# Norm scales of the linear attention: from GpSimd, group by group, to VectorE and ScalarE in three pieces

### What is the reference?

```python
# L1: linear attention; k_prime, q_prime >= 0, LN over the 128 features
qh, kh, vh = (split_heads(LN(t @ w, gamma, beta)) for t, w in ((q, wq), (k, wk), (v, wv)))
q_prime = relu(qh) + 1e-6
k_prime = (relu(kh) + 1e-6) * em
kv  = einsum('bhnd,bhne->bhde', k_prime, vh * em)
z   = 1 / (einsum('bhnd,bhd->bhn', q_prime, k_prime.sum(-2)) + 1e-6)
att = einsum('bhnd,bhde,bhn->bhne', q_prime, kv, z)
x   = x + tanh(g_xattn[1]) * LN(att.reshape(bsz, -1, 128) @ dense_w + dense_b)
# L1: expert layer, its input is the normed x
tokens = (x - mean(x)) / sqrt(var(x) + 1e-5)
logits = tokens @ Wr + br                        # 8 experts
```

### What was edited?

The statistics of the new x become scales in three pieces: groups 0 to 4, groups 5 and 6, and group 7. VectorE computes the variances of a piece, ScalarE takes the square root, VectorE the reciprocal; GpSimd does none of it any more. The rows are written later: groups 0 and 1 in step 8, group 2 in step 9, groups 3 to 6 in step 10 ahead of the last `add_x`, and group 7 at the end. In ScalarE's list the first square root opens step 8, the second follows the last step, and the third stands between the copies of groups 6 and 7. Each group's logits have a place of their own in the two banks, TensorE no longer waits for them to be read, and VectorE reads them in two operations at the end, one for the even and one for the odd groups.

```diff
     scr_ready, attT_out, y_ready = sem("scr_ready"), sem("attT_out"), sem("y_ready")
     ybn_done, ysmall, root_y, rsy_ready, y_out, y_gamma, y_beta, x_new, stats_new = (
         sem("ybn_done"), sem("ysmall"), sem("root_y"), sem("rsy_ready"), sem("y_out"), sem("y_gamma"), sem("y_beta"), sem("x_new"), sem("stats_new"))
-    new_part, new_ready, rows_ready, rowsT_ready, rowsT_out, logit_ready, logit_out = sem("new_part"), sem("new_ready"), sem("rows_ready"), sem("rowsT_ready"), sem("rowsT_out"), sem("logit_ready"), sem("logit_out")
-    last_part = sem("last_part")
+    moment_part, deviation, new_root, new_ready, rows_ready, rowsT_ready, rowsT_out, logit_ready, logit_out = sem("moment_part"), sem("deviation"), sem("new_root"), sem("new_ready"), sem("rows_ready"), sem("rowsT_ready"), sem("rowsT_out"), sem("logit_ready"), sem("logit_out")
     L, B4 = core.lin, BLOCK
     ROUNDS = NB // B4
     A, KV, K, V, Q, X, Y = core.bankA, core.bankS[0], core.bankS[1][:, 0:512], core.bankS[1][:, 512:1024], core.bankT[0], core.bankT[1], core.bankO
...
     every = lambda a: a[:].rearrange("p (o d) -> p o d", o=1).to_broadcast([P, B4, D])
     here = lambda r: 0 <= r < ROUNDS
     STEPS = range(-1, ROUNDS + 3)
-    LOGITS, TURNED = [Q[:, 0:BLOCK * E], X[:, 0:BLOCK * E]], [K, V]
+    PIECES = (range(0, 5 * B4), range(5 * B4, 7 * B4), range(7 * B4, NB))
+    of_piece = lambda k: slice(PIECES[k][0], PIECES[k][-1] + 1)
+    LOGITS, TURNED = [tile_of((Q, X)[q % 2], q // 2, BLOCK * E) for q in range(ROUNDS)], [K, V]
 
     with nc.Block() as block:
         @block.sync
...
                 wait(dve, k_beta, r + 1)
                 nc.vector.tensor_scalar(L.k[:], L.k[:], 0.0, EPS_K, ALU.max, ALU.add).then_inc(k_ready, 1)
 
-            def new_row(n):
-                wait(dve, new_ready, n // 4 + 1)
-                nc.vector.tensor_scalar(tile_of(core.xn_all, n, RW)[:, 0:D], tile_of(core.x, n), tile_of(core.mean, n, 1), tile_of(core.rstd, n, 1),
-                                        ALU.subtract, ALU.mult).then_inc(rows_ready, 1)
-
-            def last_moments():
-                dve.wait_ge(stats_new, ROUNDS)
-                four = slice(NB - BLOCK, NB)
-                moments(nc, dve, last_part, 0, core.stats[:, (NB - BLOCK) * 6:], core.mean[:, four], core.var[:, four], core.half_sum[:, four], core.half_gap[:, four])
-                nc.vector.tensor_scalar(core.var[:, four], core.var[:, four], EPS, None, ALU.add).then_inc(last_part, 1)
-
-            def logits_out(q):
-                wait(dve, logit_ready, q + 1)
-                nc.vector.tensor_tensor(tile_of(core.logits, q, BLOCK * E).rearrange("p (j e) -> p j e", e=E),
-                                        LOGITS[q % 2].rearrange("p (j e) -> p j e", e=E),
-                                        nr.router_bias[:].rearrange("p (o e) -> p o e", o=1).to_broadcast([P, BLOCK, E]), ALU.add).then_inc(logit_out, 1)
+            def variances(k):
+                wait(dve, stats_new, PIECES[k][-1] // B4 + 1)
+                wait(dve, xn_ready, ROUNDS)
+                c = of_piece(k)
+                moments(nc, dve, moment_part, 3 * k, core.stats[:, c.start * 6:c.stop * 6], core.mean[:, c], core.var[:, c], core.half_sum[:, c], core.half_gap[:, c])
+                nc.vector.tensor_scalar(core.rstd[:, c], core.var[:, c], EPS, None, ALU.add).then_inc(deviation, 1)
+
+            def scales(k):
+                wait(dve, new_root, k + 1)
+                nc.vector.reciprocal(core.rstd[:, of_piece(k)], core.root[:, of_piece(k)]).then_inc(new_ready, 1)
+
+            def new_rows(first, past):
+                for n in range(first, past):
+                    wait(dve, new_ready, [k for k in range(3) if n in PIECES[k]][0] + 1)
+                    nc.vector.tensor_scalar(tile_of(core.xn_all, n, RW)[:, 0:D], tile_of(core.x, n), tile_of(core.mean, n, 1), tile_of(core.rstd, n, 1),
+                                            ALU.subtract, ALU.mult).then_inc(rows_ready, 1)
+
+            def logits_out(odd):
+                wait(dve, logit_ready, ROUNDS - 1 + odd)
+                nc.vector.tensor_tensor(core.logits[:].rearrange("p (q x j e) -> p q x j e", x=2, j=BLOCK, e=E)[:, :, odd],
+                                        (Q, X)[odd][:, 0:ROUNDS // 2 * BLOCK * E].rearrange("p (q j e) -> p q j e", j=BLOCK, e=E),
+                                        nr.router_bias[:].rearrange("p (o u e) -> p o u e", o=1, u=1).to_broadcast([P, ROUNDS // 2, BLOCK, E]), ALU.add).then_inc(logit_out, 1)
 
             constants()
             late_constants()
...
                     divide(t - 1)
                 if here(t):
                     rectify_k(t)
+                if t == ROUNDS + 2:
+                    scales(1)
+                    new_rows(3 * B4, 7 * B4)
                 if here(t - 3):
                     add_x(t - 3)
                 if here(t - 2):
                     stats_y(t - 2)
                 if here(t):
                     mix_kv(t)
-                if here(t - 5):
-                    for n in range((t - 5) * B4, (t - 4) * B4):
-                        new_row(n)
-            last_moments()
-            for n in range(NB - 2 * B4, NB - B4):
-                new_row(n)
+                if t == ROUNDS - 1:
+                    variances(0)
+                if t == ROUNDS:
+                    scales(0)
+                    new_rows(0, 2 * B4)
+                if t == ROUNDS + 1:
+                    variances(1)
+                    new_rows(2 * B4, 3 * B4)
+            variances(2)
+            scales(2)
+            new_rows(7 * B4, NB)
             logits_out(0)
-            for n in range(NB - B4, NB):
-                new_row(n)
-            for q in range(1, ROUNDS):
-                logits_out(q)
+            logits_out(1)
 
         @block.gpsimd
         def _(pool):
...
                 wait(pool, ybn_done, r + 1)
                 wait(pool, root_y, r)
                 spread(L.stat_y[:], L.sum4[:], L.gap4[:], L.power_y[:], ysmall, r * 5)
-
-            def new_scales(g):
-                wait(pool, stats_new, g + 1)
-                st = core.stats[:, g * 24:(g + 1) * 24].rearrange("p (n c) -> p n c", c=6)
-                mean, var, gap, rstd = (t[:, 4 * g:4 * g + 4] for t in (core.mean, core.var, core.half_gap, core.rstd))
-                nc.gpsimd.tensor_tensor(gap, st[:, :, 1], st[:, :, 4], ALU.subtract).then_inc(new_part, 1)
-                nc.gpsimd.tensor_tensor(mean, st[:, :, 1], st[:, :, 4], ALU.add).then_inc(new_part, 1)
-                nc.gpsimd.tensor_tensor(var, st[:, :, 2], st[:, :, 5], ALU.add).then_inc(new_part, 1)
-                wait(pool, new_part, 8 * g + 2)
-                nc.gpsimd.tensor_tensor(gap, gap, gap, ALU.mult).then_inc(new_part, 1)
-                nc.gpsimd.tensor_scalar(mean, mean, 0.5, None, ALU.mult).then_inc(new_part, 1)
-                wait(pool, new_part, 8 * g + 5)
-                nc.gpsimd.tensor_scalar(gap, gap, 0.25 * D, None, ALU.mult).then_inc(new_part, 1)
-                wait(pool, new_part, 8 * g + 6)
-                nc.gpsimd.tensor_tensor(var, var, gap, ALU.add).then_inc(new_part, 1)
-                wait(pool, new_part, 8 * g + 7)
-                nc.gpsimd.tensor_scalar(var, var, 1.0 / D, EPS, ALU.mult, ALU.add).then_inc(new_part, 1)
-                wait(pool, new_part, 8 * g + 8)
-                nc.gpsimd.tensor_tensor(rstd, var, core.minus_half[:], ALU.pow).then_inc(new_ready, 1)
-
-            def last_power():
-                pool.wait_ge(last_part, 4)
-                four = slice(NB - BLOCK, NB)
-                nc.gpsimd.tensor_tensor(core.rstd[:, four], core.var[:, four], core.minus_half[:], ALU.pow).then_inc(new_ready, 1)
 
             nc.gpsimd.memset(L.bd4[:], 0.0).then_inc(wide, 1)
             nc.gpsimd.memset(L.eps[:], EPS_LN1).then_inc(wide, 1)
...
                     eps_q(t)
                 if here(t - 2):
                     small_y(t - 2)
-                if here(t - 4):
-                    new_scales(t - 4)
-            last_power()
 
         @block.scalar
         def _(act):
...
                 wait(act, logit_ready, q - 1)
                 nc.scalar.activation(L.rowsT[q % 2][:], TURNED[q % 2], ACT.Copy).then_inc(rowsT_out, 1)
 
+            def deviations(k):
+                wait(act, deviation, k + 1)
+                nc.scalar.activation(core.root[:, of_piece(k)], core.rstd[:, of_piece(k)], ACT.Sqrt).then_inc(new_root, 1)
+
             for t in STEPS:
+                if t == ROUNDS:
+                    deviations(0)
                 if here(t):
                     square_q(t)
                 if here(t - 3):
...
                 if t == ROUNDS + 1:
                     keep_rows(0)
                     keep_rows(1)
-            for q in range(2, ROUNDS):
+            deviations(1)
+            for q in range(2, ROUNDS - 1):
                 keep_rows(q)
+            deviations(2)
+            keep_rows(ROUNDS - 1)
 
         @block.tensor
         def _(pe):
...
 
```

(3 more changed lines are left out.)

### What does the profiler show before the change?

One profiled execution on the slowest core, in us unless ns is written; L12 is line 12 of the kernel. 1 busy time (PEld: TensorE's weight loads), 2 busy tenths in 40 slices (PEclk: granted clock), 3 DMA queues, 4 the chain that ended last, 5 costly groups with the idle time before them and its releaser, 6 DMA issues. The chain is left out here.

```text
span 1573.0 us, 39978 instructions
## 1 busy us (share of the span) xinstructions
PE 1218.2 (77%) x14170; PEld 994.2 (63%) x14170; DVE 1005.6 (64%) x2426; ACT 783.8 (50%) x2250; POOL 685.4 (44%) x1065
## 2 busy tenths in 40 slices
PE   3999996947998077750666999994199499999788
PEld 3788875637998066650554888874099266666556
DVE  6788875324665757731344888973055599999733
ACT  2555542314665056420442555541076399999842
POOL 3233421772544036736565576532545644433100
PEclk9999996977999579955785999995599599999989
DMA  7620000112221420001324000000131200000001
GB/s 243 227 63 13 13 2 5 51 51 60 73 71 49 121 87 21 1 0 46 96 78 153 26 21 13 11 3 16 52 121 56 63 17 24 10 12 8 2 14 41
DMA packets 82355, 79.83 MB, mean 51 GB/s; under 512 B 11632, under 2 KB 75120, under 8 KB 80368
## 3 DMA queue, kind: packets, MB, share of 16 engines
q1 hardware_dynamic: 73200, 58.86, 12.1%
q0 software_dynamic: 8960, 18.43, 3.5%
HBM read 46.71 MB, written 30.55 MB: 49 GB/s over the span
## 5 line engine op out<-in xcount | busy, mean ns | idle before, releaser
L427 ACT ACTIVATE big<-bankS 128x1024 f32<-128x1024 f32 x128 | 131.1, 1024 | 182.3 <-PE bankS L503 182.3
L1749 POOL DMA_INDIRECT outputs<-big,places x152 | 146.8, 966 | 159.9 <-DVE big L1782 147.8
L1799 ACT ACTIVATE key_on<-bankS,b 128x128 f32<-128x128 f32 x528 | 153.0, 368 | 85.5 <-PE bankS L1817 84.7
L1762 DVE COPY big<-w_big 128x512 f32 (+1 forms) x152 | 60.5, 398 | 200.1 <-PEq L1679 84.8
L210 DVE TENSOR_REDUCE xnT<-bankS 128x8 f32<-128x1024 f32 x128 | 156.4, 1222 | 27.6 <-PE bankS L496 27.3
L496 PE MATMUL bankS<-kz,two 32*128 32x256 f32 x1024 | 150.0, 411 | 8.5 <-ACT two L456 5.9
L1671 POOL DMA_INDIRECT rows_in<-key_neg,slots x128 | 123.6, 965 | 70.2 <-issue 37.8
L838 ACT ACTIVATE big<-big,top 128x128 f32<-128x128 f32 x512 | 152.8, 388 | 2.6 <-DVE top L690 2.6
L1817 PE MATMUL bankS<-key_on,big 128*128 128x128 f32 x1056 | 151.1, 285 | 3.7 <-issue 2.2
L1811 PE MATMUL bankT<-ident,big 128*128 128x128 f32 x152 | 43.4, 290 | 136.6 <-DMA big<-rows_in 135.9
L503 PE MATMUL bankS<-two 32*128 32x256 f32 x1024 | 146.2, 403 | 1.1 <-ACT big L427 1.1
(11 more groups left out here) (349 smaller groups left out, 3213.3 us busy)
## 6 DMA issues: line engine op xcount, KB each, us to landing
big<-rows_in SPq DMA_DIRECT2D x38, 258.0 KB, 2.8
rows_in<-key_neg SPq DMA_DIRECT2D x5, 1548.0 KB, 7.3
ctxT<-in_ctxT SPq DMA_DIRECT2D x96, 64.0 KB, 1.7
w_big<-in_w SPq DMA_DIRECT2D x2, 2304.0 KB, 14.0
big<-outputs SPq DMA_DIRECT2D x8, 512.0 KB, 4.1
back<-outputs SPq DMA_DIRECT2D x16, 256.0 KB, 3.4
w_big<-in_w SPq DMA_DIRECT2D x2, 2048.0 KB, 10.7
outputs<-big,places POOLq DMA_INDIRECT x152
```

Of the source, the lines that this page charges most:

```text
L427: nc.scalar.activation(B.probsT[n % 2][:, pair * 1024:(pair + 1) * 1024], ST[:], ACT.Exp).then_inc(expd, 1)
L1749: nc.gpsimd.indirect_dma_start(core.outputs, bass.IndirectOffsetOnAxis(ap=core.places[:, t:t + 1], axis=0), X.y[:, t % 8 * D:(t % 8 + 1) * ...
L1799: last = nc.scalar.activation(X.hT[t.in8 % 4][:, k * P:(k + 1) * P], S[t.slot][:, k * P:(k + 1) * P], w.act, bias=w.b1[:, bass.ds(e * C + ...
```

### What were the times without the change?

| | |
|---|---|
| time, median of 3 runs | 1578.99 us (1574.9 to 1583.34) |
| the profiled execution: its own time | 1574.95 us |
| its span in the profile | 1573.0 us |
| TensorE / its weight loads, busy | 1218.2 us (77%) / 994.2 us (63%) |
| VectorE busy | 1005.6 us (64%) |
| ScalarE busy | 783.8 us (50%) |
| GpSimd busy | 685.4 us (44%) |
| mean granted TensorE clock | 0.875 of full speed |

### What did the forecast say?

Later linear attention rounds were taken as bounded by a circle of short waits with GpSimd nearly always occupied, followed by a TensorE tail. Terms: 3.3 - 1.8 + 3.5 = 5.0 us gained, so 1574 us, range 1565 to 1581.

### What happened to the run time?

Change in run time: -0.51%.

| | before | after |
|---|---|---|
| time, median of 20 runs each | 1580.03 us | 1572.05 us |
| lowest to highest | 1570.35 to 1586.93 us | 1567.78 to 1579.34 us |
| ratio, 95% interval | | 0.9949 [0.9935, 0.9963] |
| the profiled execution, its span | 1574.95, 1573.0 us | 1576.94, 1575.2 us |
| GpSimd busy | 685.4 us | 664.3 us |

A forecast was written before the change was run, and what follows sets the result against it.

The forecast's parts named there:

- a gain of over 0.5%: Whole kernel: faster by over 0.5%, chance 0.25; within 0.5% had 0.69, slower by over 0.5% had 0.06.
- The rounds: Three later linear attention rounds with new scales: relieving GpSimd of scales and VectorE of early rows gives back 3.3 us.
- The first square root: ScalarE's step after the first piece: it waits for the root, so the output product starts about 1.8 us later.
- The tail: Row turns and router products on TensorE behind the rounds: end near 699.7 instead of 703.2 us, a gain of 3.5 us.
- The rows of group 3: In the tail: with a place for each group TensorE needs only rows; these should come about 683.5 us.
- 683.5 + 14 + 1: Tail: group 3's rows at 683.5 us, five turns and six products some 14 us, last turn's stall about 1 us.
- The stall ahead of the last turn: End of the tail: the last turn stalls about 1 us, its square root standing behind a copy on ScalarE.
- the two roots: ScalarE's first root delays the output product about 1.8 us; the last turn's root stalls it about 1 us.
- The clock: TensorE in the tail, taken at clock 0.50: a further 3 to 5 us gain only if its clock rises.

### Why was the prediction right in time and direction, and wrong in where the gain lies?

The forecast was 1574 us, a gain of 5 us, with a range of 1565 to 1581. Measured were 1572.05 us and a gain of 8 us (5.8 to 10.3 by the interval), so the time lies well within the range, but the forecast gain is below the interval; a gain of over 0.5%, which is what came (0.51%), had a chance of 0.25. The main cause of the gain is that each group's logits have a place of their own. With only that put into the kernel before, it took 1573.56 us against 1582.67 (ratio 0.9948), as much as the whole change (0.9949). With only the scales and rows in three pieces, the places left shared, it took 1579.70 us (ratio 0.999, interval 0.9971 to 1.0009): no gain that can be measured. In that kernel TensorE again waited for a read, whose place in VectorE's list was chosen for the test, so a better place might have shown a little more.

- **The rounds, forecast 3.3 us.** The three rounds got 3.2 us shorter (42.32 to 39.13 us). This step held, and its reason, that both engines had to be relieved, held in two of the three rounds: moving only the rows out of the kernel before left the rounds at 13.90, 14.21 and 13.90 us, and putting the rows back into the changed kernel brought two of them back from 13.05 to over 14.0 us. In the first of the three there were no rows yet, and there GpSimd's scales alone cost 0.9 us.
- **The first square root, forecast 1.8 us lost.** Measured 1.4 us: from the last key addition to the next output product the time went from 10.57 to 11.97 us, as ScalarE's first work of that step stood behind it; with this root moved behind the scaling of y it was 10.58 us again.
- **The tail, forecast 3.5 us.** From the statistics that VectorE takes of the last output product to the first routing operation it got 3.5 us shorter (26.51 to 23.05 us), and again 23.05 us with the first root moved. The number is right, but two of its terms missed and cancelled, which is luck. The rows of group 3 were forecast at 683.5 us, 6.5 us behind the last output product of before; the turn that needs them started 7.4 us behind VectorE's statistics. What the forecast left out is that the rows run beside GpSimd's last gain: the sixteen rows took 6.1 us and not 4.1. With that gain done on 4 of each 128 columns, the rest left out, they took 4.1 us, the turn started 2.0 us sooner and the stage was 2.05 us shorter. On the other side the forecast's own terms, 683.5 + 14 + 1, add up to 698.5 us, and it put the end at 699.7: it allowed 16.2 us from the turn to the end, and 15.3 us were measured to the last read of the logits. The stall ahead of the last turn, forecast as 1 us, measured 0.64.
- **Which part of the change pays, and here the prediction failed.** It put down 1.5 us net to the scales and rows in pieces (3.3 less 1.8) and 3.5 us to the tail with its new places. The new places alone gave 6.7 us in the stage, 6.3 of them in the tail, nearly twice the term for them; the pieces brought nothing on top that can be measured. They win 3.2 us in the rounds, but the tail of the changed kernel is 2.8 us longer than with the places alone (23.05 against 20.23 us, from VectorE's statistics on), of which 2.0 us are the slow rows and 0.64 us the third root, and the first root costs 1.4 us ahead of it. (In these two traces only 0.3 us of that root is left at VectorE's statistics, 25.39 against 25.13 us behind the last key addition, in part because the output product of group 6 ran slower with the places alone, 5.3 against 4.5 us.) The prediction priced the two roots, at 1.8 and 1 us, but not the slow rows, and it did not ask what the places would give without the pieces.
- **The clock.** The prediction kept a further gain for the case that TensorE's clock rises. In the tail it did not: 15.3 us at clock 0.50. In the last output product it did, 2.9 us in the trace after and 5.5 us before. But it also took 2.9 us in the kernel with only the new places and in the one with only the rows moved out, whose TensorE instructions up to there are those of before, and with the first root moved, where they are those of the changed kernel, it took 5.5 us again. Of the 2.6 us at most 1.4 reach the end of the stage by an estimate: VectorE took the statistics of the fast product 1.2 us behind its end and those of the slow one at once. With the first root moved, the product started 1.84 us sooner within the stage but took 5.5 us, and the stage gained 0.5 us, as this would have it. So up to 1.4 of the 6.8 us by which the two stages differ is that clock, and what is left is close to the forecast of 5. In the comparison of many runs such differences are averaged, and there the whole change and the places alone stand together at a gain of 8 to 9 us. That figure is more than the 6.8 us of the two traces; why is not settled, and the interval reaches down to 5.8 us.

### What carries over to other kernels?

When an engine waits for a result to be read out of a shared place, look at what stands ahead of the read in the reader's list: 192 more columns of PSUM gave here all that the change gave. An operation that is moved off a busy engine has to be followed to the end of the stage; 3.2 us won in the rounds were spent again on two square roots and on rows that met GpSimd's work. Try each part of a change alone: the sum came out near the measured stage here although one of the two parts gave nothing. And compare two traces from a mark within the stage, since 9 us of shift ahead of it hid a gain of 6.8, and take the mark on the engine that comes next: a product 2.6 us faster was worth at most 1.4 us, as VectorE was not yet free for it.

### What did the runs show of the hardware?

Rows on VectorE took up to four times as long beside full-width GpSimd work. The instructions that touch the rows' tile in the tail of the changed kernel (duration ns: least, median, most):

```profile
L1117 DVE TENSOR_SCALAR key_neg<-x,mean,rstd x16: 333/338/1420, 687.0 to 692.8; 128x128 f32<-128x128 f32 x16
```

Most take 0.34 us, but the first two took 1.17 and 1.42 us, while GpSimd's two operations of 1.26 us kept their length. With these cut to 0.21 and 0.25 us the sixteen rows took 4.14 us in all. The Trainium skill, "SBUF — State Buffer", section "Who interferes with whom", says that VectorE and GpSimd share one pair of memory ports, that a `tensor_scalar` can take both pairs, and that then one of the two blocks for the whole instruction of the other. The trace agrees: the two slow rows, of 1.17 and 1.42 us, took about as long as a GpSimd operation each (1.26 us). Whether these rows use both pairs of ports no run shows by itself.

TensorE's clock was at either of its two levels, 1.2 or 2.4 GHz, in the same product of kernels whose TensorE instructions up to it were the same (5.5 us in the kernel before, 2.9 us with only the new places; 2.9 us in the changed kernel, 5.5 us with the first root moved), and in the tail of the changed kernel it stayed at 1.2 GHz through 15.3 us in which the array counted as busy for 14.3. The Trainium skill, "TensorE: Matmul & The Clock Gate", section "What's actually happening", says that the chip's watch over TensorE runs freely and does not start with the kernel. The first observation agrees with that (2.9 against 5.5 us for one product). What kept the tail at the low level was not tried.
